# The first batch of attention 0: tokens split before the query weights, half of the queries before the first scores, biases and wo's low parts on GpSimd

**Trace summary.** How to read it: one execution, slowest core, us unless ns; L and a number is a source line. 1 busy time by engine, 2 the same in 40 slices (tenths; PEclk the granted TensorE clock), 3 DMA queues, 4 the chain that set the end, 5 groups by cost and what they waited for, 6 DMA issues and landing times. The chain is left out here.

```text
span 899.1 us, 14020 instructions
## 1 busy us (share of the span) xinstructions
PE 842.5 (94%) x4816; PEld 696.0 (77%) x4816; DVE 671.9 (75%) x1379; ACT 448.3 (50%) x1110; POOL 384.4 (43%) x275
## 2 busy tenths in 40 slices
PE   4799999997999999999988999999999899999987
PEld 4477777765788888888876888888888778787865
DVE  5766767765755446644479988888899999999876
ACT  3899999994433326333454233333353434344314
POOL 1445455453120000000326666655575666776544
PEclk9999999999999999999999999999999999999999
DMA  8000000000333233333213332222233333131102
GB/s 296 25 25 1 26 1 0 1 1 1 94 105 98 79 103 121 112 119 105 94 70 118 108 120 81 115 95 88 97 117 118 118 117 117 71 118 51 55 1 94
DMA packets 19875, 73.64 MB, mean 82 GB/s; under 512 B 3824, under 2 KB 3824, under 8 KB 15856
## 3 DMA queue, kind: packets, MB, share of 16 engines
q1 hardware_dynamic: 19824, 72.99, 23.5%
HBM read 70.88 MB, written 2.10 MB: 81 GB/s over the span
## 5 line engine op out<-in xcount | busy, mean ns | idle before, releaser
L437 POOL TENSOR_TENSOR a_p<-a_p,a_rinv 128x1024 f32<-128x1024 f32 x64 | 94.7, 1501 | 108.3 <-DVE a_rinv L603 108.3
L177 POOL TENSOR_TENSOR a_wq0l<-a_q_raw,a_wq0h 128x768 fp32r<-128x768 f32 x32 | 63.2, 1988 | 145.2 <-ACT a_wq0h L149 145.2
L476 ACT ACTIVATE a_p<-a_sc,a_nmax 128x256 f32<-128x256 f32 (+1 forms) x256 | 112.9, 453 | 2.6 <-DVE a_nmax L578 2.6
L177 POOL TENSOR_TENSOR a_wq1l<-a_q_raw,a_wq1h 128x768 fp32r<-128x768 f32 x32 | 63.0, 1982 | 58.2 <-ACT a_wq1h L149 58.2
L1058 DVE SCALAR_TENSOR_TENSOR f_gated<-f_th,banks 128x512 f32<-128x512 f32 x28 | 19.2, 687 | 91.2 <-ACT f_th L968 91.2
L578 DVE CUSTOM_DVE_ANT_0 a_sc<-a_ps_s,a_bias 128x256 f32<-128x256 f32 (+1 forms) x256 | 74.4, 346 | 7.5 <-PE a_ps_s L722 7.2
L968 ACT ACTIVATE f_th<-banks 128x512 f32<-128x512 f32 x28 | 16.7, 598 | 111.2 <-PE banks L283 111.2
L1530 DVE TENSOR_TENSOR early<-banks,early 128x1536 f32<-128x1536 f32 (+2 forms) x48 | 58.5, 1219 | 15.1 <-PE banks L283 13.4
L924 POOL TENSOR_TENSOR f_ln_rstd<-f_ln_ve,mhalf 128x2 f32<-128x2 f32 x4 | 2.8, 697 | 142.9 <-DVE f_ln_ve L215 142.9
L1537 DVE TENSOR_REDUCE a_sc<-early 128x12 f32<-128x1536 f32 (+2 forms) x48 | 58.1, 1211 | 0.6
L758 PE MATMUL a_ps_t<-ident,a_p 128*128 128x128 f32 x384 | 55.2, 281 | 2.8 <-ACT a_pt_k L501 2.7
(11 more groups left out here) (317 smaller groups left out, 2769.8 us busy)
## 6 DMA issues: line engine op xcount, KB each, us to landing
a_q_raw<-wqkv SPq DMA_DIRECT2D x15, 1536.0 KB, 6.3
a_p_raw<-wproj SPq DMA_DIRECT2D x16, 1024.0 KB, 4.8
gu_raw<-ffn SPq DMA_DIRECT2D x28, 512.0 KB, 4.1
early<-ffn SPq DMA_DIRECT2D x28, 256.0 KB, 2.7
a_xs<-hidden SPq DMA_DIRECT2D x4, 512.0 KB, 3.5
x<-hidden SPq DMA_DIRECT2D x1, 2048.0 KB, 13.8
out<-x SPq DMA_DIRECT2D x8, 256.0 KB, 2.0
a_q_raw<-wqkv SPq DMA_DIRECT2D x4, 384.0 KB, 3.3
```

What stands on the lines that cost most here:

```text
L177: self.nc.gpsimd.tensor_tensor(self.wq2[e][1][:, kc, :], self.q_raw[:, kc, :], self.wq2[e][0][:, kc, :].bitcast(F32), ALU.subtract).then_i ...
L437: nc.gpsimd.tensor_tensor(p[:, c % 2, :, :], p[:, c % 2, :, :], spread(rinv[:, c % 2, t, :], 2, p.shape[-1]), ALU.mult).then_inc(done, 1)
L476: last = nc.scalar.activation(p[:, c % 2, j, :], s[:, c % 2, j, :], ACT.Exp, scale=-1.0, bias=nmax[:, c % 2, j:j + 1], accum_out=rsum[:, c ...
```

**Old kernel.**

- time, median of 3 runs (lowest to highest): 901.48 us (899.18 to 901.93)
- the profiled execution's own time: 900.85 us
- its span: 899.1 us
- PE / DVE / ACT / POOL busy over the span: 842.5 / 671.9 / 448.3 / 384.4 us
- PE busy in 0 to 10, 10 to 20, 20 to 30, 30 to 40 us: 1.94, 6.64, 6.21, 8.94 us
- DVE busy in the same: 2.27, 8.41, 8.40, 6.67 us
- ACT busy in the same: 4.34, 3.12, 5.81, 9.47 us
- ACT busy in 40 to 50, 50 to 60 us: 9.59, 10.00 us
- wo's split: high part on ACT, low part on DVE: 1.89 us from 29.73, 3.21 us from 38.05
- one normalisation on POOL (128x1024) over all batches: 1501 ns

**Computes.**

```python
# L0 attention: 32 query heads of 16, one shared key/value head
q = (hidden @ Wq).reshape(b, s, 32, 16)
kv = hidden @ Wkv
k, v = kv[..., :16], kv[..., 16:]
scores = einsum('bqhd,bkd->bhqk', q, k) * 16 ** -0.5
bias = slopes[:, None, None] * (pos[None, None, :] - pos[None, :, None])
scores = where(causal, scores + bias, -inf)
out = einsum('bhqk,bkd->bqhd', softmax(scores), v).reshape(b, s, h)
x = layernorm(hidden + out @ Wo)
# then: RMS norm + SwiGLU (512 -> 1792 -> 512), attention with 32 heads of 128
# (8 key/value heads), a linear layer whose weights are decoded from latents
```

**Modification.** The load of the first batch's tokens is cut in two halves with the load of wkv between them. ScalarE splits the tokens ahead of wq, makes wo's high part in four pieces around the first half of the queries, and takes the second half of the queries after the exponentials of chunk 0. VectorE makes the four biases of chunk 0 and the low parts of wk, wv, the tokens and wq. GpSimd makes the other 28 biases, and wo's low part in four pieces. TensorE projects the second half of the queries after the first scores. VectorE's wait for the residual's tokens moves to the residual.

```diff
--- before.py
+++ after.py
@@ -337,7 +337,7 @@
         x_in, xs_in, wkv_in, wo_in = sem("x_in"), sem("xs_in"), sem("wkv_in"), sem("wo_in")
         wq_in = [sem(f"wq_in{i}") for i in range(2)]
         const = sem("const")
-        w_hi, w_lo = sem("w_hi"), sem("w_lo")
+        w_hi, w_lo, wo_lo, bias_sb, xs2_in = sem("w_hi"), sem("w_lo"), sem("wo_lo"), sem("bias_sb"), sem("xs2_in")
         xt_ps, xt_hi, xt_lo = sem("xt_ps"), sem("xt_hi"), sem("xt_lo")
         q_ps, q_hi, q_lo = sem("q_ps"), sem("q_hi"), sem("q_lo")
         k_ps, kb_hi, kb_lo, v_ps, v_sb = sem("k_ps"), sem("kb_hi"), sem("kb_lo"), sem("v_ps"), sem("v_sb")
@@ -354,7 +354,7 @@
         x_view = hidden.rearrange("s (h p) d -> p (s h) d", p=P)
         xs_view = hidden.rearrange("s (h p) d -> s p h d", p=P)
         CONSTS = 11
-        NW = 5
+        NW = 4
         STEPS, TAIL = range(NC0), range(NC0, NC0 + 3)
 
 
@@ -383,8 +383,9 @@
 
         @block.sync
         def _(sp):
-            sp.dma_start(xs[:], xs_view[0]).then_inc(xs_in, 16)
+            sp.dma_start(xs[:, :, 0:D // 2], xs_view[0][:, :, 0:D // 2]).then_inc(xs_in, 16)
             sp.dma_start(wkv_raw[:], wkv.rearrange("(c p) n -> p c n", p=P)).then_inc(wkv_in, 16)
+            sp.dma_start(xs[:, :, D // 2:D], xs_view[0][:, :, D // 2:D]).then_inc(xs2_in, 16)
             for i in range(2):
                 sp.dma_start(wq_raw[:, 2 * i:2 * i + 2, :],
                              wq.rearrange("(c p) n -> p c n", p=P)[:, 2 * i:2 * i + 2, :]).then_inc(wq_in[i], 16)
@@ -424,6 +425,13 @@
                                              fill=MASKED, base=P, pattern=[[-1, B]], channel_multiplier=1))
             assert own.k == CONSTS
             nc.gpsimd.memset(sh.dec, 0.0).then_inc(dec_zero, 1)
+            for slot in range(QH, H0):
+                slope = alibi_slopes(H0)[chunk_head(slot // QH, slot % QH)]
+                nc.gpsimd.tensor_scalar_mul(bias[:, slot, :], distance[:], slope).then_inc(bias_sb, 1)
+            for kc in range(KC):
+                pool.wait_ge(w_hi, NW + kc + 1)
+                nc.gpsimd.tensor_tensor(wo2[1][:, kc, :], wo_raw[:, kc, :], wo2[0][:, kc, :].bitcast(F32),
+                                        ALU.subtract).then_inc(wo_lo, 1)
 
             def power(b):
                 pool.wait_ge(var_sb, b + 1)
@@ -451,9 +459,11 @@
             act.wait_ge(wkv_in, 16)
             nc.scalar.activation(wk2[0][:], spread(wkv_raw[:, :, 0:DH0], 2, P // DH0), ACT.Copy).then_inc(w_hi, 1)
             nc.scalar.activation(wv2[0][:], spread(wkv_raw[:, :, DH0:], 2, P // DH0), ACT.Copy).then_inc(w_hi, 1)
-            for i in range(2):
-                act.wait_ge(wq_in[i], 16)
-                nc.scalar.activation(wq2[0][:, 2 * i:2 * i + 2, :], wq_raw[:, 2 * i:2 * i + 2, :], ACT.Copy).then_inc(w_hi, 1)
+
+            def wo_high(kcs):
+                act.wait_ge(wo_in, 16)
+                for kc in kcs:
+                    nc.scalar.activation(wo2[0][:, kc, :], wo_raw[:, kc, :], ACT.Copy).then_inc(w_hi, 1)
 
             def q_high(b, k):
                 act.wait_ge(q_ps, 2 * b + k + 1)
@@ -489,9 +499,6 @@
                     lagging = c < NC0 + 2 and (before or c >= 2)
                     if more and c == NC0 - 1:
                         q_high(b + 1, 0)
-                    if not before and c == 1:
-                        act.wait_ge(wo_in, 16)
-                        nc.scalar.activation(wo2[0][:], wo_raw[:], ACT.Copy).then_inc(w_hi, 1)
                     if (before or c >= 4) and c % 2 == 0:
                         act.wait_ge(pv_ps, KC * b + c // 2 - 1)
                         nc.scalar.activation(ot2[0][:, (c // 2 - 2) % KC, :], ps_o[:, 0:B], ACT.Copy).then_inc(ot_hi, 1)
@@ -512,14 +519,20 @@
                                              ps_t[:, c % 2, :].rearrange("p (j n) -> p j n", j=QH), ACT.Copy).then_inc(pt_act, 1)
                     if c < NC0:
                         exponentials(g, c, 0, p0, sc0, nmax0, max0, exp0, before or c >= 2)
+                    if not before and c == 0:
+                        q_high(0, 1)
                     if more and c == NC0 - 1:
                         q_high(b + 1, 1)
 
             x_high(0)
+            for i in range(2):
+                act.wait_ge(wq_in[i], 16)
+                nc.scalar.activation(wq2[0][:, 2 * i:2 * i + 2, :], wq_raw[:, 2 * i:2 * i + 2, :], ACT.Copy).then_inc(w_hi, 1)
             act.wait_ge(const, CONSTS)
             k_high(0)
-            for k in range(2):
-                q_high(0, k)
+            wo_high((0, 1))
+            q_high(0, 0)
+            wo_high((2, 3))
             work(0, STEPS, False, True)
             with act.Fori(1, S - 1) as b:
                 work(b, STEPS, True, True)
@@ -568,6 +581,7 @@
                 return sh.x[:, bass.ds(2 * b + t, 1), :].rearrange("p a d -> p (a d)")
 
             def residual(b):
+                dve.wait_ge(x_in, 16)
                 for t in range(2):
                     dve.wait_ge(wo_ps, 2 * b + t + 1)
                     out = tile(b, t) if isinstance(b, int) and b == S - 1 else res[:, t, :]
@@ -589,6 +603,8 @@
                         q_low(b + 1, 0)
                     if c < NC0:
                         dve.wait_ge(s1_ps, g + 1)
+                        if not before and c >= 1:
+                            dve.wait_ge(bias_sb, QH * c)
                         if before or c >= 2:
                             dve.wait_ge(exp0, g - 1)
                         for j in range(QH):
@@ -620,8 +636,6 @@
                         nc.vector.tensor_copy(vt[:], ps_y[:, 1, 0:B]).then_inc(vt_sb, 1)
                     if c == 2:
                         v_copies(b)
-                    if not before and c == 2:
-                        low(4, wo2[1][:], wo_raw[:], wo2[0][:])
                     if more and c == 5:
                         x_low(b + 1)
                     if before and c == 6:
@@ -637,25 +651,19 @@
                         for t in range(NT // 2):
                             nc.vector.tensor_scalar_mul(sh.xr[:, t, :], sh.x[:, t, :], rms["rstd"][:, t:t + 1])
 
-            def biases(slots):
-                for slot in slots:
-                    slope = alibi_slopes(H0)[chunk_head(slot // QH, slot % QH)]
-                    own.step(nc.vector.tensor_scalar_mul(bias[:, slot, :], distance[:], slope))
-
             own.step(nc.vector.memset(v[:], 0.0))
             dve.wait_ge(const, CONSTS)
-            biases(range(H0 // 4))
-            x_low(0)
+            for slot in range(QH):
+                slope = alibi_slopes(H0)[chunk_head(0, slot)]
+                own.step(nc.vector.tensor_scalar_mul(bias[:, slot, :], distance[:], slope))
             low(0, wk2[1][:], spread(wkv_raw[:, :, 0:DH0], 2, P // DH0), wk2[0][:])
             low(1, wv2[1][:], spread(wkv_raw[:, :, DH0:], 2, P // DH0), wv2[0][:])
+            x_low(0)
             for i in range(2):
                 low(2 + i, *(x[:, 2 * i:2 * i + 2, :] for x in (wq2[1], wq_raw, wq2[0])))
-            biases(range(H0 // 4, H0 // 2))
             k_low(0)
-            biases(range(H0 // 2, H0))
             q_low(0, 0)
             own.settle()
-            dve.wait_ge(x_in, 16)
             work(0, STEPS, False, True)
             for b in range(1, S - 1):
                 work(b, STEPS, True, True)
@@ -668,12 +676,13 @@
 
             def x_transposed(b):
                 pe.wait_ge(xs_in, 16 * b + 16)
-
                 if isinstance(b, int) and b == 1:
                     pe.wait_ge(v_sb, 2)
                 elif not isinstance(b, int):
                     pe.wait_ge(res_sb, 2 * b - 2)
                 for k in range(2):
+                    if isinstance(b, int) and b == 0 and k == 1:
+                        pe.wait_ge(xs2_in, 16)
                     for c in range(2):
                         for t in range(2):
                             at = 256 * c + 128 * t
@@ -694,6 +703,8 @@
                 if not (isinstance(b, int) and b == 0):
                     pe.wait_ge(q_lo, 4 * b + 2)
                 for kc in range(KC):
+                    if isinstance(b, int) and b == 0 and kc % 2 == 0:
+                        pe.wait_ge(xt_lo, kc // 2 + 1)
                     last = product3(nc, k_bank(b), [w[:, kc, :, :].rearrange("p r d -> p (r d)") for w in wk2],
                                     [x[:, kc, :] for x in xt2], kc == 0, kc == KC - 1)
                 last.then_inc(k_ps, 1)
@@ -781,7 +792,7 @@
                 pe.wait_ge(ot_lo, KC * b + m + 1)
                 if m == 0:
                     if t == 0:
-                        pe.wait_ge(w_lo, NW)
+                        pe.wait_ge(wo_lo, KC)
                     if isinstance(b, int) and b == S - 1:
                         pe.wait_ge(res_sb, 2 * S - 2)
                     elif t == 0:
@@ -840,13 +851,12 @@
 
             pe.wait_ge(const, 2)
             x_transposed(0)
-            pe.wait_ge(xt_lo, 2)
             pe.wait_ge(w_lo, 2)
             k_transposed(0)
```

(6 more changed lines are left out.)

**After the run.** New time over old: 1.008, so slower.

The kernel became slower: 908.23 us (median of 8 runs, 904.32 to 913.07) against 901.43 us for the kernel before (8 runs, 899.18 to 903.07), a ratio of 1.008 with a 95% interval of 1.0052 to 1.0109.

What follows compares the result with a forecast made beforehand. The prediction took the first 36 us, a chain of short steps over four engines, as the bound: 3.7 us from chunk 1, plus 0.3 for wo, minus 0.4 for the load, gives 3.6 us and 897.9 us, range 895.8 to 900.4.

Steps and rivals of the forecast that it cites:

- GpSimd's 28 biases and four wo pieces: GpSimd's list at the start: by an estimate done near 22 us, ahead of its first normalisation.
- the first scores some 6 us earlier: TensorE at the start: first scores, at 24.35 us before, start some 6 us earlier.
- Chunk 1: VectorE at the start, behind the second half of the queries: chunk 1 at 25.8 us instead of 29.52.
- the copy of the values: End of the start's path, at 35.22 us before: moves with chunk 1, earlier by about 3.7 us.
- wq's low parts: VectorE's split of wq at the start: ready near 11.7 us instead of 15.5.
- the first half of the queries: TensorE's 24 products at the start, partly at the lower clock as before: end near 16.3 us.
- The hold-up of wq by the extra load: Loads at the start: issuing the extra load may hold wq up by 0.4 us.
- taking wo's low part off VectorE: VectorE relieved of 3.21 us; 0.3 us gain allowed, as ScalarE is nearly full from 36 to 58 us.
- the strongest way to no gain: GpSimd and VectorE slow each other, GpSimd's list ends after 30 us, first normalisations late as before; about 901 us.
- the later stages: Everything behind the start: should just shift, carrying the sum of 3.6 us through.

Runs made afterwards that it cites:

- the second profile of the change: The kernel after the change run once more with no edit, against the kernel before on the same chip: 908.17 us, ratio 1.0048.
- the kernel with the short list: The kernel after the change with 20 of GpSimd's 28 biases moved to VectorE: 900.43 us, ratio 0.9961 to the kernel before.

**Why the prediction was wrong.**

I predicted 897.9 us and a gain of 3.6 us, with 0.04 for slower; the kernel took 908.23 us, 6.8 us more than before. The step that failed is one term: that GpSimd's 28 biases and four wo pieces would be done near 22 us, ahead of its first normalisation. They were done at 36.7 us.

**The main cause.** The kernel became slower because GpSimd came to its first normalisation 11 us after the input was ready: its list of biases and wo pieces, which stands ahead of it, was too long. GpSimd makes a bias, a product of a 128x256 tile with a constant, in 0.96 us from start to start (26.90 us for 28; one lasts 850 ns at the median). An end near 22 us leaves 0.43 us for each, after the start at 4.97 and the 4.92 us of wo's low parts, and the prediction names no row for that price. A quarter of the 1501 ns that I had noted for a normalisation of 128x1024 would be 0.38 us. But 1501 is the mean of two forms: in the kernel before, those of 128x1024 last 1896 ns and those of 128x512 1106. From the profile after:

```profile
L445 POOL TENSOR_TENSOR a_p<-a_p,a_rinv 128x1024 f32<-128x1024 f32 x3 | 5.7, 1893 | 3.1 <-DVE a_rinv L619 3.1
L445 POOL TENSOR_TENSOR a_p<-a_p,a_rinv 128x512 f32<-128x512 f32 x2 | 2.1, 1041 | 0.0
```

A quarter of the right figure is 0.47 us, still half of the true price. With wo's low parts the list ran from 4.97 to 36.7 us. The first normalisation, whose input was ready at 25.5, waited behind it; TensorE stood for 9.25 us and ScalarE for 11.78 us; and the 5.8 us that the start had gained turned into 3.6 us lost at the first transposes (38.66 against 35.02) and 3.7 at the end of attention 0. Three kernels show it from three sides. With wo's low part back on VectorE the list ended 4.7 us earlier, the first transposes came 4.7 us earlier, and the time was that of the kernel before (903.28 against 903.16 us). The kernel before, with nothing but idle products on GpSimd until 39.4 us, took 911.42 us. And the change with only 8 biases left on GpSimd took 900.43 against 903.43 us: a gain of 3.0 us (interval of the ratio 0.9936 to 0.9986), where I had forecast 3.6 for the whole change.

**VectorE's price for the same work.** 16 such biases took VectorE 3.31 us, 0.21 us from start to start; GpSimd's 0.96 us are over four times that. The Trainium skill says in "GPSIMD Engine Reference", section "4.1 Engine selection", that GpSimd does elementwise work with two inputs about twice as slowly as VectorE and with one input at roughly line rate. This trace disagrees for the product with a constant, 0.96 us against 0.21 us, and the measurement decides. A row of the same size doesn't give the price either: GpSimd's cast of a 128x256 tile to fp32 took 0.40 us in the kernel before.

**The start: right in kind, too small in size.** I expected the first scores some 6 us earlier; they came 7.9 us earlier (16.41 against 24.35). Chunk 1 came at 23.95, where I had 25.8, and the copy of the values 5.8 us earlier, where I had 3.7. wq's low parts were ready at 11.2 (I had 11.7), and the first half of the queries was projected by 14.3, not 16.3: I had some of its products as slow as before, but they started 0.12 us apart nearly from the first on, while the first seven of the kernel before started 0.21 us apart. The hold-up of wq by the extra load, 0.4 us in my sum, didn't come: its second high part started at 8.86 in place of 9.15. The 0.3 us for taking wo's low part off VectorE no run shows by itself, as every run that moved it changed GpSimd's list too.

**The way to the other side.** What I had called the strongest way to no gain named the place, GpSimd's list ending after 30 us, but gave the engines' slowing each other as the reason, and 901 us as the price. After the change that is a small part of it: GpSimd's biases lasted 905 ns on average against 850 at the median, which is some 1.5 us over all 28, and VectorE's wq subtraction took 1.23 us, half of 2.35 being 1.18. The list was long mainly by the bare cost of its products. And 901 us assumed that normalisations as late as before cost nothing; these were 5.5 us later than before (36.72 against 31.18).

**Contention was real for another form.** With the biases on GpSimd as products of two tensors (128x1024, 2.15 us each from start to start) its list was done with them at 19.9 us, yet the kernel took 909.6 us: a 128x512 subtraction on VectorE with both operands in SBUF took 2.38 us in place of 0.68, one with an operand in PSUM kept its 0.67. The Trainium skill, "SBUF — State Buffer", section "Who interferes with whom", says that the port pair which the two engines share is an exclusive lock, and that a VectorE instruction with two SBUF inputs contends with a GpSimd instruction that reads SBUF. The subtractions agree: 2.38 - 0.68 = 1.7 us lost each, less than one GpSimd product of 2.15. Beside GpSimd's products with a constant, which read SBUF too, the same two subtractions took 0.68 and 0.88 us, so there the trace shows little of it. With wo's low parts on GpSimd beside the 16 biases on VectorE, these took 6.68 us in place of 3.31.

**What the late list doesn't explain.** Attention 0 lost 3.7 us in one profile of the change and 3.2 in the other, the medians 6.8 (908.23 against 901.43) and 4.7 (908.17 against 903.43). I had let the later stages just shift; in the two profiles they took 689.7 and 691.0 us in place of 686.0, though no instruction changed there. Both profiles of the change show five short falls of the granted clock in that stretch, where that of the kernel before shows three; a fall of 3.4 us at half the clock costs up to 1.7 us. In the second profile of the change two of the five lie elsewhere. So falls can account for most of the rest in the first profile and for up to 3.4 of 5.0 us in the second. That the change causes more of them isn't shown, and two things speak against it as the whole account. With the 28 biases back on VectorE there were three falls, as in the kernel before, and the later stages still took 689.5 us. And the mean granted clock was 0.988 over 43 runs of the kernel before and 0.981 over 18 of the change. That is some 12 us more at half the clock in each run, and in the two profiles attention 0 alone has 10 and 14 us more than in that of before, so that little is left for the later stages. The cause of this part of the loss stays open.

**What to carry to other kernels.**

Work that is moved to an engine with idle time stands in that engine's list: count when the list ends, and compare it with the first thing on it that others wait for. Price an operation by a row of the same operation on the same engine, and look whether a group's mean mixes forms; a quarter of another form's duration was wrong here by a factor of two or more, and 28 times over. An early GpSimd list may hold only what fits ahead of its first duty; here 8 biases and wo's low parts did, 28 didn't.

**What the runs showed of the hardware that I had not expected.**

- A GpSimd product of a 128x256 tile with a constant lasts 850 ns, nearly half as long as a product of two tensors four times its size in the normalisation (128x1024, 1893 ns after the change).
- GpSimd products of two tensors stretched VectorE's subtractions with both operands in SBUF to 3.5 times (0.68 to 2.38 us), while its products with a constant left them nearly alone (0.68 and 0.88 us for the same two). VectorE's own products with a constant were stretched by GpSimd's too: 16 biases took 4.68 us in place of 3.31 in the kernel before with idle products on GpSimd.
- After the wait of 9.25 us TensorE came back at the lower granted clock (0.50): eight transposes in 1.97 us, against 1.04 before and 1.03 in the kernel with the short list.
